# Later starts for some loads, and three weight loads in two halves each, ahead of a TensorE-bound loop

### Which function is being tuned?

```
x = x + (einsum('bct,bcd->bdt', x, W0[subject]) + bias[subject])        # channels, 8 matrices
x = x + x @ W_base.T + scale * (((x @ Wt.T) @ A[e].T) @ B_w[e].T) @ Wp.T  # time, 4 adapters of rank 16
x = x + einsum('bct,bcd->bdt', x, W2[condition])                        # channels, 200 matrices
x = x + x @ W3.T + s[a] * (x @ A3[a].T) @ Bm[a].T                       # time, 8 adapters of rank 16
```

### What does the change do?

- On ScalarE's queue W0 (two copies of 128 KB) and the adapters' indices (128 KB) are no longer issued at the start, but when the second half of wpt has landed, the indices first.
- wbase, w3t and wt come as two loads of 512 KB each. N1A goes half by half over the contraction, its four column blocks now in four banks, and is taken out by four additions instead of one; PT waits for wt by halves.
- x tiles 1 to 3 are fetched after the first rows of W2 were stored and read back; the second half of the r table is stored after that store's issue. VectorE adds the identity to W2's rows ahead of two of r's subtractions.
- Around the first two pairs, the coupling of the picked adapters moves into the column sums, the picks come later on VectorE, and the second pair's z is taken out later.

```diff
--- before.py
+++ after.py
@@ -19,6 +19,7 @@
 WARM_UP = 10
 PEEL = 2
 U_BANK = (1, 2, 3, 6)
+N1A_BANK = (4, 0, 1, 2)
 FIRST = PEEL * 2 * GP
 CHUNKS = 8
 
@@ -176,8 +177,9 @@
         w0_f = l_sb[:, :, :].rearrange("p j n -> p (j n)").rearrange("p (s c) -> p s c", s=NS)
 
         loaded = {n: sem("loaded_" + n) for n in
-                  ("bwt", "w3t", "a3t", "bmt", "wbase", "wt", "a1t", "small", "subjects", "adapters", "w0")}
+                  ("bwt", "a3t", "bmt", "a1t", "small", "subjects", "adapters", "w0")}
         wpt_loaded = [sem(f"wpt_loaded{i}") for i in range(2)]
+        wbase_loaded, w3t_loaded, wt_loaded = ([sem(f"{name}_loaded{i}") for i in range(2)] for name in ("wbase", "w3t", "wt"))
         x_loaded = [sem(f"x_loaded{i}") for i in range(GP)]
         w2_loaded = [sem(f"w2_loaded{i}") for i in range(2)]
         w2_first_stored = sem("w2_first_stored")
@@ -202,7 +204,7 @@
         u_done, u_f_ready, u_hi_ready = sem("u_done"), sem("u_f_ready"), sem("u_hi_ready")
         n13_done, n13_hi_ready, n13_ready = sem("n13_done"), sem("n13_hi_ready"), sem("n13_ready")
         pg_done, pg_f_ready, p_hi_ready, p_ready = sem("pg_done"), sem("pg_f_ready"), sem("p_hi_ready"), sem("p_ready")
-        u_table_ready = sem("u_table_ready")
+        u_table_ready, n1a_done = sem("u_table_ready"), sem("n1a_done")
         v_done, v_ready, own_a_ready = sem("v_done"), sem("v_ready"), sem("own_a_ready")
         pick_e_ready, picked_done, pick_a_ready = sem("pick_e_ready"), sem("picked_done"), sem("pick_a_ready")
         sum_done, sum_ready, sum_stored = sem("sum_done"), sem("sum_ready"), sem("sum_stored")
@@ -235,11 +237,17 @@
                 sp.dma_start(wpt_sb[:, chunk, :], wpt[:, chunk, :]).then_inc(wpt_loaded[i], 16)
             sp.dma_start(small_sb[:, :], small).then_inc(loaded["small"], 16)
             sp.dma_start(a3t_sb, a3t).then_inc(loaded["a3t"], 16)
-            sp.dma_start(wbase_sb[:], wbase).then_inc(loaded["wbase"], 16)
-            sp.dma_start(n3_sb[:], w3t).then_inc(loaded["w3t"], 16)
+            for i in range(2):
+                chunk = slice(KT // 2 * i, KT // 2 * (i + 1))
+                sp.dma_start(wbase_sb[:, chunk, :], wbase[:, chunk, :]).then_inc(wbase_loaded[i], 16)
+            for i in range(2):
+                chunk = slice(KT // 2 * i, KT // 2 * (i + 1))
+                sp.dma_start(n3_sb[:, chunk, :], w3t[:, chunk, :]).then_inc(w3t_loaded[i], 16)
             sp.dma_start(q3_sb, bmt).then_inc(loaded["bmt"], 16)
             sp.dma_start(a1t_sb, a1t).then_inc(loaded["a1t"], 16)
-            sp.dma_start(wt_sb, wt).then_inc(loaded["wt"], 16)
+            for i in range(2):
+                chunk = slice(KT // 2 * i, KT // 2 * (i + 1))
+                sp.dma_start(wt_sb[:, chunk, :], wt[:, chunk, :]).then_inc(wt_loaded[i], 16)
 
             def fetch_x(t, j):
                 sp.dma_start(x_f[j][:, :, :].rearrange("p k n -> p (k n)"),
@@ -262,15 +270,16 @@
                 sp.dma_start(r_table[RANKS * hl:RANKS * hl + E1 * RK, :], qn_part.bitcast(f32)).then_inc(table_stored, 16)
                 sp.dma_start(r_table[RANKS * hl + E1 * RK:RANKS * hl + RANKS, :], q3_part.bitcast(f32)).then_inc(table_stored, 16)
 
-            for j in range(GP):
-                fetch_x(j, j)
+            fetch_x(0, 0)
             store_r_table(0, r_hi_ready, qn_hi, q3_hi)
-            store_r_table(1, r_lo_ready, qn_lo, q3_lo)
             sp.wait_ge(w2_plus_i, 1)
             sp.dma_start(w2_batch[0:FIRST, :], w2_rows[0:FIRST, :]).then_inc(w2_first_stored, 16)
+            store_r_table(1, r_lo_ready, qn_lo, q3_lo)
             sp.wait_ge(w2_first_stored, 16)
             for h in range(2):
                 fetch_w2(h, h)
+            for j in range(1, GP):
+                fetch_x(j, j)
             for t in range(GP, GP + 2):
                 sp.wait_ge(x_ready, t - GP + 1)
                 fetch_x(t, t - GP)
@@ -342,17 +351,24 @@
             pe.wait_ge(loaded["a3t"], 16)
             pe.wait_ge(q_ready, KT)
             accumulate(bank[5][:, 0:128], both_q, lambda k: a3t_sb[:, k, :]).then_inc(qat_done, 1)
-            pe.wait_ge(loaded["wbase"], 16)
-            for m in range(KT):
-                last = accumulate(bank[4][:, cols(m)], lambda k: wbase_sb[:, k, cols(m)], lambda k: a3t_sb[:, k, :])
-            last.then_inc(pg_done, 1)
+            for half in range(2):
+                pe.wait_ge(wbase_loaded[half], 16)
+                for m in range(KT):
+                    for k in range(KT // 2 * half, KT // 2 * (half + 1)):
+                        last = nc.tensor.matmul(bank[N1A_BANK[m]][:, 0:128], wbase_sb[:, k, cols(m)], a3t_sb[:, k, :],
+                                                start=(k == 0), stop=(k == KT - 1))
+                    if half:
+                        last.then_inc(n1a_done, 1)
             for k in range(KT):
                 pe.wait_ge(n3_ready, k + 1)
                 last = nc.tensor.matmul(bank[7][:, :], both_q(k), n3_sb[:, k, :], start=(k == 0), stop=(k == KT - 1))
             last.then_inc(qn_done, 1)
             pe.wait_ge(loaded["a1t"], 16)
-            pe.wait_ge(loaded["wt"], 16)
-            accumulate(bank[6][:, :], lambda k: a1t_sb[:, k, :], lambda k: wt_sb[:, k, :]).then_inc(pt_done, 1)
+            for k in range(KT):
+                if k % 2 == 0:
+                    pe.wait_ge(wt_loaded[k // 2], 16)
+                last = nc.tensor.matmul(bank[6][:, :], a1t_sb[:, k, :], wt_sb[:, k, :], start=(k == 0), stop=(k == KT - 1))
+            last.then_inc(pt_done, 1)
 
             def n13_product(m):
                 need(pe, u_f_ready, m)
@@ -426,6 +442,7 @@
                     pe.wait_ge(n13_ready, k + 1)
                     for part in range(2):
                         nc.tensor.matmul(bank[7][:, :], ones_r[:, :], n13[:, k, part, :], start=(k == 0 and part == 0), stop=False)
+                picked_coupling()
                 nc.tensor.matmul(bank[7][:, :], pick_e[0:64, :], qn_sb[0:64, :], start=False, stop=False)
                 pe.wait_ge(pick_a_ready, 1)
                 nc.tensor.matmul(bank[7][:, :], pick_a[:, :], q3_sb, start=False, stop=True).then_inc(sum_done, 1)
@@ -447,7 +464,6 @@
                             nc.tensor.matmul(g_ps[even][:, :], x_hl[j][:, k, xp, :], n13[:, k, np_, :],
                                              start=(k == 0 and xp == 0 and np_ == 0), stop=False)
                     if isinstance(h, int) and t == 0:
-                        picked_coupling()
                         channel_products(0, 0, 1)
                     need(pe, r_loaded[parity * GP + j], 16 * group_use(h, parity))
                     need(pe, z_ready, t + 1)
@@ -475,9 +491,6 @@
         @block.scalar
         def _(act):
             act.dma_start(subj_i[:, :], subjects).then_inc(loaded["subjects"], 16)
-            for copy in range(2):
-                act.dma_start(w0_f[64 * copy:64 * copy + 64, :, :], w0t).then_inc(loaded["w0"], 16)
-            act.dma_start(adapters_sb[:, :, :], adapters.to_broadcast([128, 2, B])).then_inc(loaded["adapters"], 16)
 
             def load_subjects(h, j):
                 return nc.values_load_multi_w_load_instructions(
@@ -535,6 +548,10 @@
 
             act.wait_ge(ones_ready, 1)
             nc.scalar.copy(ones_r[:, :], ones[:, :]).then_inc(ones_r_ready, 1)
+            act.wait_ge(wpt_loaded[1], 16)
+            act.dma_start(adapters_sb[:, :, :], adapters.to_broadcast([128, 2, B])).then_inc(loaded["adapters"], 16)
+            for copy in range(2):
+                act.dma_start(w0_f[64 * copy:64 * copy + 64, :, :], w0t).then_inc(loaded["w0"], 16)
             act.wait_ge(loaded["subjects"], 16)
             first_subjects = [load_subjects(0, j) for j in range(GP)]
             second_subjects = [load_subjects(1, j) for j in range(GP)]
@@ -597,7 +614,8 @@
                     even = j % 2
                     if not isinstance(h, int) or t >= 1:
                         g_high(t - 1, 1 - even)
-                    z_high(t, even)
+                    if not isinstance(h, int) or t != 1:
+                        z_high(t, even)
                     if j < GP - 1 or before_end(h, 1):
                         z_swap(t + 1, 1 - even)
                     if j < 1 or before_end(h, 1):
@@ -610,6 +628,7 @@
                         pair_w0(load_subjects(h + 2, j), parity, j)
                     if isinstance(h, int) and t == 0:
                         w2_high(1, 1)
+                        z_high(1, 1)
                         l_high(0, 0)
                         act.wait_ge(sum_done, 1)
                         nc.scalar.copy(sum_f, bank[7][:, :]).then_inc(sum_ready, 1)
@@ -678,8 +697,9 @@
                     rows = slice(64 * hl + RB * b, 64 * hl + RB * b + RB)
                     nc.vector.tensor_scalar(r_of_a[rows, :], a_by_pair[rows, :, b], r_row[rows, 1:2], r_row[rows, 0:1],
                                             ALU.mult, ALU.add).then_inc(r_row_ready, 1)
```

(46 more changed lines are left out.)

### What does the profiler show before the change?

The page is one execution under the profiler, slowest core; times in us unless marked ns, Lnnn a source line. Parts: engine busy times, 40 slices in busy tenths (PEclk is TensorE's granted clock), DMA queues, the critical chain, the costliest instruction groups (busy, mean ns, idle before and its releaser), DMA issues.

```text
span 344.3 us, 7616 instructions
## 1 busy us (share of the span) xinstructions
PE 335.5 (97%) x1587; PEld 269.8 (78%) x1587; DVE 253.5 (74%) x501; ACT 229.7 (67%) x636; POOL 188.0 (55%) x284
## 2 busy tenths in 40 slices
PE   7899998999999999999999999999999999999995
PEld 7845556878888888888888888888888888888884
DVE  2689989977777777777777777676777777777644
ACT  1149746767777777777686867676767777766640
POOL 1207898746656565655555556565455645565420
PEclk9999999999999999999999999999999999999999
DMA  7996692999889878888998797979898889886532
GB/s 190 413 406 165 147 323 79 245 312 296 240 255 240 251 241 253 254 242 229 248 250 255 232 263 233 255 238 251 241 241 268 224 252 243 240 246 200 182 124 93
DMA packets 53523, 82.30 MB, mean 239 GB/s; under 512 B 22513, under 2 KB 23026, under 8 KB 52866
## 3 DMA queue, kind: packets, MB, share of 16 engines
q1 hardware_dynamic: 47904, 62.81, 62.2%
q0 software_dynamic: 5296, 18.91, 17.9%
q10 hardware_dynamic: 306, 0.39, 0.5%
HBM read 62.16 MB, written 19.92 MB: 238 GB/s over the span
## 4 chain that ended last, share of the span: by engine, by line
PE 81%; DVE 7%; DMA 7%; issue 1%; SPq 1%; ACT 1%; ACTq 1%; POOL 0%; DVEq 0%; POOLq 0%
PE bank L447 50%; PE bank L398 12%; PE bank L317 8%; PE bank L455 4%; PE bank L454 4%; DMA n_sb<-w3t 3%; DMA w_rows<-w,small_sb 3%; PE bank L380 2%; DVE u_table L627 2%; DVE x_hl L627 1%; DVE n L627 1%; DVE w_b L627 1%; DVE s_sb L732 1%; DVE l_hl L627 0%; DVE l_sb L756 0%
## 5 line engine op out<-in xcount | busy, mean ns | idle before, releaser
L447 PE MATMUL bank<-n,x_hl 128*128 128x512 f32 x768 | 189.6, 396 | 0.0
L447 PEld LDWEIGHTS bank<-n,x_hl 128*128 128x128 f32 x768 | 140.2, 189 | 28.5
L949 POOL TENSOR_TENSOR zs<-zw 128x128 f32<-128x128 f32 x64 | 45.0, 703 | 106.9 <-DVE zw L773 106.8
L783 DVE SCALAR_TENSOR_TENSOR out_sb<-s_sb,beta_cols,bank 128x512 f32<-128x512 f32 x63 | 46.9, 747 | 59.4 <-issue 41.6
L926 POOL DMA_INDIRECT r_sb<-r_table,r_at x64 | 66.9, 1046 | 9.8 <-issue 2.6
L398 PE MATMUL bank<-g_hl,l_hl 128*128 128x512 f32 x189 | 53.7, 393 | 0.0
L627 DVE TENSOR_TENSOR x_hl<-x_f,x_hl 128x512 fp32r<-128x512 f32 x64 | 51.1, 798 | 2.0 <-ACT x_hl L516 0.8
L499 ACT CAST w_b<-w_table 128x64 fp32r x128 | 24.4, 243 | 41.5 <-issue 41.5
L529 ACT CAST g_hl<-bank 128x512 fp32r<-128x512 f32 x64 | 37.2, 582 | 17.3 <-PE bank L455 17.0
L493 ACT CAST u_sb<-u_table 128x256 fp32r x128 | 45.4, 403 | 2.0 <-issue 1.7
L627 DVE TENSOR_TENSOR g_hl<-bank,g_hl 128x512 fp32r<-128x512 f32 (+1 forms) x65 | 43.8, 676 | 2.4 <-ACT g_hl L529 2.3
(11 more groups left out here) (119 smaller groups left out, 299.2 us busy)
## 6 DMA issues: line engine op xcount, KB each, us to landing
x_f<-xt SPq DMA_DIRECT2D x64, 256.0 KB, 3.7
s_sb<-sum_batch SPq DMA_DIRECT2D x128, 128.0 KB, 3.8
out<-out_sb SPq DMA_DIRECT2D x63, 256.0 KB, 4.5
w_f<-w_batch SPq DMA_DIRECT2D x32, 128.0 KB
w_batch<-w_rows SPq DMA_DIRECT2D x1, 1792.0 KB, 8.5
u_table<-wpt SPq DMA_DIRECT2D x2, 512.0 KB, 6.1
wbase_sb<-wbase SPq DMA_DIRECT2D x1, 1024.0 KB, 9.1
n_sb<-w3t SPq DMA_DIRECT2D x1, 1024.0 KB, 11.5
```

The costliest lines, as they stand in the source:

```text
L447: nc.tensor.matmul(g_ps[even][:, :], x_hl[j][:, k, xp, :], n13[:, k, np_, :], start=(k == 0 and xp == 0 and np_ == 0), stop=False)
L783: nc.vector.scalar_tensor_tensor(out_sb[slot], s_sb[slot][:, :], beta_cols[:, bass.ds(t, 1)], out_ps[even][:, :], ALU.mult, ALU.add).then_ ...
L949: nc.gpsimd.tensor_tensor(zs[even][:, :], zw[even][:, 0:128], zw[even][:, 128:256], ALU.add).then_inc(zs_ready, 1)
```

### How long did it take before?

| | |
|---|---|
| time, median of 3 | 346.67 us (346.41 to 346.92) |
| profiled execution | 346.24 us, span 344.3 us |
| TensorE busy | 335.5 us, 97% |
| VectorE, ScalarE, GpSimd busy | 253.5, 229.7, 188.0 us |
| granted TensorE clock | full speed in every slice |
| GB/s in 0 to 5, 5 to 10, 10 to 15, 15 to 20, 20 to 25 us | 148, 294, 404, 401, 442 |
| chain that ended last | PE 81%, DVE 7%, DMA 7% |

### What happened to the run time?

The kernel now needs 0.7% more time.

The changed kernel takes 348.87 us (median of 7, 347.39 to 349.61) against 346.05 us for the kernel before on the same chips (median of 7, 345.57 to 346.92). The ratio is 1.007, with a 95% interval of 1.0051 to 1.0089: it is slower by 0.7%, where 345.0 us was forecast. Its profiled execution took 348.89 us, with a span of 346.8 us.

The account below looks back on a forecast made before the run. TensorE was taken to set the end, its work alone forming the chain after about 58 us, so only an earlier steady part gains: 1.3 us at the front plus 0.4 us around the first pairs, 346.67 - 1.7 = 345.0 us, range 343.7 to 346.6.

Parts of the forecast that it names:

- VectorE has the chain from 27 us, the gather of W2 ends 2 us earlier, and u comes 1.3 us earlier: VectorE, 27.1 to 57.9 us: released by W2's gather, about 2 us earlier, then by u, 1.3 us earlier with TensorE.
- the new order around the first pairs takes 0.4 us out of TensorE's waits: First pairs: the new order takes part of TensorE's waits of 0.46 and 0.74 us, counted as 0.4 us.
- wpt, a3t and wbase land about 1 us earlier, and halves of wbase take its wait away: Start: loads about 1 us earlier remove TensorE's 0.62 and 0.37 us waits; halves of wbase remove 0.33 us.
- all of these 1.3 us reach the product with w3t: Start: the full 1.3 us gained on wpt and wbase waits should reach the product with w3t.
- the strongest way to the other side: Indices take 7.3 us, land at 15.7; w3t additions start at 17.3, not 15.86; about 347.9 us; slower: chance 0.11.
- the second half of w3t at about 14.6 us: Start: w3t in halves lands earlier, at about 13.3 and 14.6 us instead of 15.63.
- what TensorE gains ahead of 27 us reaches the end: Whole kernel: the steady TensorE part begins earlier, so the early 1.3 us count fully in the 1.7 us gain.
- x tile 1, which I had said would be in time: Before the first pairs: no later waits for x, since x 1 to 3 are needed only from about 35 us.
- The step on the extra additions for N1A: VectorE: three extra adds for N1A, about 0.5 us, sit where VectorE still has slack.

### Why was the prediction wrong?

**The forecast was 345.0 us, a gain of 1.7 us; the change costs 0.7%, 348.87 against 346.05 us.** The main cause is the order of VectorE's work, in two places, and not the loads: with these two places put back and all loads left changed the ratio is 1.0012, and its interval does not touch that of the changed kernel.

| kernel | ratio to before | 95% interval |
|---|---|---|
| changed | 1.0070 | 1.0051 to 1.0089 |
| changed, W2's addition put back on VectorE | 1.0029 | 1.0010 to 1.0048 |
| changed, order around the first two pairs put back | 1.0046 | 1.0029 to 1.0063 |
| both put back, all loads still changed | 1.0012 | 0.9995 to 1.0029 |

W2's addition costs 0.0041 or 0.0034 of 346 us, 1.4 or 1.2 us; the order around the first pairs costs 0.0024 or 0.0017, 0.8 or 0.6 us. Together that is the whole loss but for 0.4 us, which is not clear of noise. For W2's addition the intervals of each pair just meet or lie apart; for the order they overlap, so its share of the time is an estimate. What carries it is that both ways through the table agree and that the traces show both mechanisms. W2's addition was not moved by itself in the kernel before, so whether its early place costs as much beside the old loads is not shown.

**Step "VectorE has the chain from 27 us, the gather of W2 ends 2 us earlier, and u comes 1.3 us earlier": wrong, and this is the term that cost most.** The gather did end earlier: W2's addition ran at 25.71 instead of 27.14 us. But the change puts that addition ahead of two subtractions for the r table, so that they now stand behind the gather, and the addition releases GpSimd's products on W2's rows. With these running, the second subtraction, which reads two operands of SBUF, took 1.53 instead of 0.68 us, and the first u (the first block of the table of left factors) came at 28.88 instead of 28.34 us. With the addition alone put back the subtraction took 0.68 us and the first u came at 27.34 us, 1.54 us earlier than in the changed kernel; but 0.99 us of that is that this execution was ahead already at VectorE's step before these (23.85 instead of 24.84 us), and 0.55 us belong to the place of the addition.

What reaches TensorE differs by execution. In three other kernels that keep the addition early (the order around the first pairs put back; that and SyncE's order put back; nothing put back, but TensorE's wait ahead of the pick filled with extra products) VectorE waited 0.88 to 1.17 us for the gather, the subtraction took 1.52 or 1.53 us, and TensorE then waited 0.69 to 0.98 us for the first u. In the two with the addition put back and the additions to w3t left where they were it did not wait for it. In the changed kernel's own profiled execution TensorE was itself late there, by its wait for w3t, and the late u held it up by less than 0.2 us; so the 1.2 to 1.4 us come from the times of many executions and not from that trace. How they divide between the wait for the gather and the slower subtraction was not tried.

That the slower subtraction is a collision of the two engines is seen over the whole stretch from 22 to 42 us of one and the same kernel, the one before (nanoseconds least, median, most):

```profile
L627 DVE TENSOR_TENSOR u_table<-s_sb,u_table x4: 678/1696/1971, 32.3 to 36.1; 128x512 fp32r<-128x512 f32 x4
L627 DVE TENSOR_TENSOR n<-bank,n x3: 676/677/679, 31.7 to 41.5; 128x512 fp32r<-128x512 f32 x3
```

and of the one with the order and the addition put back, where GpSimd idled for 2.69 us, up to 33.08 us, while the u tables were taken:

```profile
L644 DVE TENSOR_TENSOR n<-bank,n x4: 675/678/692, 31.0 to 40.9; 128x512 fp32r<-128x512 f32 x4
L644 DVE TENSOR_TENSOR u_table<-s_sb,u_table x4: 675/678/680, 31.6 to 33.4; 128x512 fp32r<-128x512 f32 x4
```

The same 128x512 subtraction takes 0.68 us whenever one operand is in PSUM (n<-bank); with both in SBUF it takes 0.68 us with GpSimd idle, and up to 1.97 us with GpSimd at work. GpSimd pays too: its first product on W2's rows took 1.34 us in the changed kernel, where it ran beside such a subtraction, and 1.04 us in the kernel before. The Trainium skill, "SBUF — State Buffer", section "Who interferes with whom", says the same: a VectorE instruction with two SBUF inputs contends with a GpSimd instruction that reads SBUF, and one with at most one such input, outside VectorE's two-port modes, does not. The trace agrees, with 1.53 against 0.68 us for the subtraction and 0.68 us for the form with PSUM.

**Step "the new order around the first pairs takes 0.4 us out of TensorE's waits": wrong in sign.** It does remove the wait of 0.46 us for the first pair's z. But it moves the coupling of the picks into the column sums, and on VectorE it puts the last pick, without which TensorE cannot end the column sums, behind the second pair's z, which ScalarE makes only behind its conversion of W2. VectorE idled 2.40 us there and TensorE 2.06 us, for 0.46 us saved. I had read which waits the reordering could remove, and not what each moved instruction would now stand behind.

**With that wait the granted clock fell from 2.4 to 1.2 GHz, which the prediction did not think of.** It read 0.50 from 54 to 56 us, and the second pair's twelve products took 4.20 instead of 2.96 us, 1.24 us more. With eight extra products filling the wait and nothing else changed the clock stayed at 1.00, the twelve took 2.96 us, and the kernel took 347.97 us, 0.9 us below the changed one by the medians, with intervals that overlap (ratio 1.0036 to 1.0076 against 1.0051 to 1.0089). By the ratios that is 0.0014 of 346 us, 0.5 us. In the profiled executions the clock fell with each wait of 2.06 to 2.09 us ahead of the pick's product, in two of the four before the wait had ended, but not with one of 2.41 us ahead of the product with w3t, in the kernel with the x tiles and the r table's second half back in their old places; so the length of a wait alone does not tell whether the clock falls, and what else does was not tried. The Trainium skill, "TensorE: Matmul & The Clock Gate", section "What's actually happening", describes it as a gate that a lack of activity closes to half rate; the trace agrees for these waits, with 0.50, and the wait of 2.41 us did not show it.

**Step "wpt, a3t and wbase land about 1 us earlier, and halves of wbase take its wait away": right in its sum.** N1A started at 11.49 instead of 12.84 us, 1.35 us earlier. In this execution the first product with wpt began only 0.22 us earlier (6.24 instead of 6.46 us) and still waited 0.39 us; the rest came from the second half and from wbase.

**Step "all of these 1.3 us reach the product with w3t": wrong.** It started at 16.75 instead of 16.51 us. VectorE does the indices' arithmetic ahead of its additions to w3t, and the indices, now issued at 7.4 us, took 7.4 us to land; VectorE idled 1.43 us for them and not for w3t. That is the mechanism I had named as the strongest way to the other side, with 7.3 us and a start of the additions at 17.3 us; they started at 16.41 us. I had given it a small chance, although the only row on that load said 7.3 us and no other row spoke for less. Its 347.9 us (its own 17.3 - 15.86 = 1.44 us on 346.67 us would rather give 348.1 us) was nearer to the measured time than my own, but by chance: the product began only 0.24 us later than before, and the loss arose behind it. The forecast also had the second half of w3t at about 14.6 us; with the additions to w3t put first, VectorE waited for it until 15.45 us.

**Step "what TensorE gains ahead of 27 us reaches the end": wrong for this kernel.** With order and W2's addition put back and the additions to w3t ahead of the indices', that product started at 15.07 us, 1.44 us earlier than before, and the ratio was still 1.0007 (0.9989 to 1.0025). VectorE was the first to take the gain back: it waited for w3t's second half, did the indices' arithmetic behind it, and gave the first u at 28.39 us, where it came at 28.34 us before. Then ScalarE waited 2.42 us for x tile 1, which I had said would be in time; it was wanted at 37.2 us, and ScalarE went on at 39.6 us. In the changed kernel itself that wait was 1.34 us. With that tile fetched at the start too, the ratio was 1.0004 (0.9988 to 1.0020): then z waited for GpSimd, which had waited 2.66 us for the r table. TensorE looks full from 13 to 46 us, but with a start of it 1.4 us earlier VectorE, ScalarE and GpSimd, each with its fixed order, became in turn the one to be waited for.

**The step on the extra additions for N1A was right in that they did not matter:** four took 0.87 us where one had taken 0.68 us, 0.19 us more and not the 0.5 us allowed.

What stays open: why the order around the first pairs, changed alone with all loads as before, costs less (ratio 1.0014, 0.9994 to 1.0033) than beside the changed loads (differences of 0.0017 to 0.0024). The intervals allow that it is the same. The two profiled executions run alike from the second pair to the fifth (the fifth pair's z r starts at 72.41 us in the one with the order alone and at 72.40 us in the changed kernel); then the changed kernel's VectorE waited 3.10 us for rows of the column sums read back from memory, where the other waited 1.07 us for them, although both had issued these loads alike, in twos at 68.9 and at 71.4 us, and TensorE lost 1.32 us against the other up to the seventh pair. So over half of the 2.47 us of that one execution came behind loads that landed late, and whether the change makes that likelier, or it was chance, was not tried. The remaining 0.4 us with both put back is not clear of noise either.

### What carries over to other kernels?

When a load or a result is brought forward, list what it releases on the other engines and what those will run against: here an earlier start of GpSimd more than doubled a VectorE subtraction on the chain. When an instruction is moved within an in-order program, read what it will now stand behind, up to the engine that feeds that; here a wait of 2 us on TensorE cost a further microsecond in the products behind it, because the clock fell. A start 1.4 us earlier in one engine's rows is a gain only if the programs of all the others can follow, so look at the wait of each of them up to the hand-over to the steady loop.

### What did the runs show of the hardware?

- A VectorE subtraction of 128x512 took 0.68 us or up to 1.97 us (2.07 us in the kernel with the order put back), by whether GpSimd was at work, and only in the forms with both inputs in SBUF; with one input in PSUM it took 0.67 to 0.69 us throughout. GpSimd's product of 128x512 took 1.34 us beside such a subtraction and 1.04 us without.
- TensorE's granted clock fell to half after a single wait of 2.06 us in a stretch that was otherwise full of matmuls, and read 1.00 again from 58 us on. A wait of 2.41 us in another place left it at 1.00, and the eight products behind that wait took the 3.70 us that they take elsewhere. Of twelve executions of one kernel with the wait ahead of the pick, two show a mean clock of 0.999 and 1.000; they took 345.84 and 346.44 us, against a median of 347.34 us of the other ten.
- A load of 128 KB that sends the same 1 KB of indices to 128 partitions took 6.6 to 7.7 us from issue to landing in every place where it was put. At the very start, with only the subjects' 0.5 KB ahead of it on its queue, it went with a stretch of 130 GB/s at a DMA busy share of 0.53 and a wait of 1.94 us for wpt; that the load is the reason was not tried apart.
- The clock's column said 1.00 in the first microseconds while the same 32 passes took 6.65 us in one kernel and 3.81 us in another: there the lengths of the passes tell more than the column.
